# Decoder with two layers on one core: -max of the gated stage as bf16 parts, and new orders in three stages

## The edit

- Gated stage: -max is split into three bf16 parts (rounded, rest rounded, rest of the rest). They lie in memory beside the causal mask on 64 + 3 x 4 partitions, and one bf16 product with a matrix of an identity and head selectors makes mask and -max together, in place of a bf16 mask product over 512 columns and float32 products with 4 rows. The rows go out as three parts and come back by three transfers. GpSimd fills mask and selectors. The context's gate products come before everything else, pair of groups by pair. The query-key product of the next group goes ahead of `attended`, `neg_max` runs two groups ahead, and DVE's loop begins with `weights`.
- Attention: the copy of the transposed cross attention goes from DVE to ACT, after the exponentials; DVE's normalization for self attention moves behind the next `shift`.
- Delta: on PE, ACT, DVE and POOL, steps of the next group's front and the last group's tail move between those of the core; the spikes' transposing copy goes from POOL to ACT.

Attention:

```diff
+    def a_at(g):
+        act.wait_ge(s["at_ps"], g + 1)
+        if g >= 1:
+            act.wait_ge(s["wo_ps"], g)
+        act.activation(attT[:, :, :].rearrange("p b t -> p (b t)"), J[at_fill["at", g, 0] % 2][:, 0:256], ACT.Copy)\
+            .then_inc(s["at"], 1)
...
         if n + 1 in order:
             a_exp(n + 1, 1)
+        if ok(p - 2):
+            a_at(p - 2)
         n = 4 * p + 2
...
             total(n + 1)
-        if ok(p + 2):
-            normed("self", p + 2)
         if p == -1:
             cross_setup()
         if n in order:
             out_cross(p - 1, 0)
-        if ok(p - 2):
-            d_at(p - 2)
         n = 4 * p + 2
         if ok(p + 1):
             d_zv(p + 1, 1)
         if n + 1 in order:
             shift(n + 1)
+        if ok(p + 2):
+            normed("self", p + 2)
         if n in order:
```

Delta (FILLS; then PE, ACT, POOL, DVE):

```diff
-has("ss", it - 1, 0, 1, 2, 3)
+has("ss", it - 1, 0, 1)
 has("k", it + 1, 2, 3)
+has("ss", it - 1, 2, 3)
...
         if core:
             products(it, 0, 1)
+        if front:
+            f_kq("k", it + 1, 2, 3)
+        if core:
+            products(it, 1, 0)
         if tail:
             t_ss(it - 1, 2, 3)
-        if core:
-            products(it, 1, 0)
-        if front:
-            f_kq("k", it + 1, 2, 3)
         if core:
             products(it, 1, 1)
         if front:
             f_kq("q", it + 1, 0, 1)
+        if core:
+            products(it, 2, 0)
+        if front:
             f_cb(it + 1)
-        if core:
-            products(it, 2, 0)
...
+        if core:
+            xw(it, 4, 1)
+            products(it, 5, 1)
         if front:
             f_bk(it + 1, 0, 1)
         if core:
-            xw(it, 4, 1)
-            products(it, 5, 1)
+            ax(it, 5, 0)
         if tail:
             t_ff(it - 1, 2)
+        if core:
+            ax(it, 5, 1)
         if front:
             f_bk(it + 1, 2, 3)
         if core:
-            ax(it, 5, 0)
...
+            values(it, 0)
         if tail:
             t_ff(it - 1, 3)
+        if core:
+            xw(it, 5, 0)
         if ahead:
             f_au(it + 2)
         if core:
-            values(it, 0)
-            xw(it, 5, 0)
+            values(it, 1)
         if tail:
             t_dn(it - 1)
         if core:
-            values(it, 1)
             xw(it, 5, 1)
         if front:
             f_kr(it + 1, 0, 1)
         if core:
             y(it, 0)
             y(it, 1)
+            o(it, 0)
+            o(it, 1)
         if front:
             f_kr(it + 1, 2, 3)
-        if core:
-            o(it, 0)
-            o(it, 1)
...
+    def spikes(g):
+        act.wait_ge(s["spikes_in"], 16 * g)
+        if g >= 2:
+            act.wait_ge(s["cb_ps"], nth_of("cb", g - 2))
+            act.wait_ge(s["al_rd"], nth_of("al", g - 2, 3))
+        act.activation(SPK[g % 2].rearrange("p j (b t) -> p (j b) t", t=S), spk8[:, :, :].rearrange("p t n -> p n t"), ACT.Copy).then_inc(s["spikes"], 1)
...
+        if front:
+            f_kq("k", it + 1, 2, 3)
         if core:
             first_inverse(it, 0)
         if tail:
@@ -2679,7 +2696,6 @@
         if core:
             first_inverse(it, 1)
         if front:
-            f_kq("k", it + 1, 2, 3)
             f_kq("q", it + 1, 0, 1)
             f_cb(it + 1)
...
+            x_out(it, 2, 0)
+            x_out(it, 2, 1)
         if tail:
             t_rstd(it - 1)
         if core:
-            x_out(it, 2, 0)
-            x_out(it, 2, 1)
...
+        if 1 <= it + 2 < NG:
+            spikes(it + 2)
+        if core:
+            w_out(it, 5, 0, 1)
         if tail:
             t_silu(it - 1, 2)
         if core:
-            w_out(it, 5)
+            w_out(it, 5, 2, 3)
+            values(it, 0)
         if tail:
             t_silu(it - 1, 3)
+        if core:
+            x_out(it, 5, 0)
         if ahead:
...
-            values(it, 0)
-            x_out(it, 5, 0)
+            values(it, 1)
         if front:
             f_alpha(it + 1, 0, 1)
         if core:
-            values(it, 1)
             x_out(it, 5, 1)
...
-        if tail:
-            residual(it - 1)
-        if core:
...
+        if tail:
+            residual(it - 1)
+        if core:
...
-        if 1 <= it + 2 < NG:
-            spikes(it + 2)
...
-        if tail:
-            t_y(it - 1)
...
-            turned(it, 2, 0)
         if front:
             f_al(it + 1, 2)
             f_al(it + 1, 3)
         if tail:
-            t_z(it - 1)
+            t_y(it - 1)
         if core:
             masked(it, 4, 1)
             scale(it, 3, 2)
             scale(it, 3, 3)
+            turned(it, 2, 0)
+        if tail:
+            t_z(it - 1)
+        if core:
...
+            turned(it, 4, 0)
         if tail:
             t_hidden(it - 1, 1)
+        if core:
+            masked(it, 6, 1)
         if front:
             f_bk(it + 1, 0, 1)
         if core:
-            turned(it, 4, 0)
-            masked(it, 6, 1)
+            turned(it, 4, 1)
         if tail:
             t_hidden(it - 1, 2)
         if front:
             f_bk(it + 1, 2, 3)
-        if core:
-            turned(it, 4, 1)
```

Gated:

```diff
+M3 = sb("neg_max_parts", [128, 3, 128], BF16, ctx=ctx)
+left = sb("neg_max_left", [128, 128], ctx=ctx)
+low = slice(S, S + 3 * NHX)
+mb = sb("mask_and_max", [128, NT, 128], BF16, ctx=ctx)
+picks = sb("pick_rows", [128, NHX, S], ctx=ctx)
+pick = sb("mask_and_pick", [128, NHX, S], BF16, ctx=ctx)
...
+m_rows = nc.dram_tensor("gated_max_rows", (3, NT * NHX, 128), BF16, kind="Internal").ap()
 
 @block.sync
 def _(sp):
     for g in range(NG):
-        sp.dma_start(cgA[:, g, :], ctxT[g, :, :]).then_inc(s["ctx_in"], 16)
+        sp.dma_start(cgA[:, g, :], ctxT[g, :, :]).then_inc(s[f"ctx_in{g // 2}"], 16)
+    for k in range(3):
+        r = S + k * NHX
+        sp.dma_start(picks[r:r + NHX, :, :], sel[0:NHX, 0:NHX, 0:S]).then_inc(s["picks_in"], 16)
     for g in range(NG):
         sp.dma_start(ctkA[:, g, :, :, :], ctx_tok[g, :, :, :, :]).then_inc(s["ctk_in"], 16)
     sp.dma_start(wF[:, :, :], w_moe1).then_inc(moe1_loaded, 16)
     sp.wait_ge(s["neg_max_rows"], 1)
-    sp.dma_start(m_rows, M[:, :]).then_inc(s["rows_out"], 16)
+    sp.dma_start(m_rows.rearrange("k r t -> r k t"), M3[:, :, :]).then_inc(s["rows_out"], 16)
     sp.wait_ge(s["rows_out"], 16)
-    sp.dma_start(Mh[:, :, :], m_rows.rearrange("(i h) t -> h i t", h=NHX)).then_inc(s["heads_in"], 16)
-    sp.wait_ge(s["heads_in"], 16)
+    for k in range(3):
+        r = S + k * NHX
+        sp.dma_start(mb[r:r + NHX, :, :], m_rows[k, :, :].rearrange("(i h) t -> h i t", h=NHX)).then_inc(s["heads_in"], 16)
+    sp.wait_ge(s["heads_in"], 16 * 3)
...
+    for h in range(NHX):
+        pool.tensor_copy(pick[0:S, h, :], identb[0:S, 0:S])
+    pool.tensor_copy(mb[0:S, :, :].rearrange("p i (b t) -> p (i b) t", t=S),
+                     cmT[0:S, 0:S].unsqueeze(1).to_broadcast([S, 2 * NT, S])).then_inc(s["mask_set"], 1)
+    pool.wait_ge(s["rows_set"], 2)
+    pool.wait_ge(s["mask_set"], 1)
+    pool.wait_ge(s["picks_in"], 16 * 3)
+    pool.tensor_copy(pick[low, :, :], picks[low, :, :]).then_inc(s["mask_set"], 1)
...
+    def ctx_gates(j):
+        if j % 2 == 0:
+            pe.wait_ge(s[f"ctx_in{j // 2}"], 32)
+        for i in range(4):
+            at = (4 * j + i) * 2 * NHX
+            pe.matmul(bank[2][:, at:at + 2 * NHX], cgA[:, j, i * 128:(i + 1) * 128], gw[:, :],
+                      start=j == 0 and i == 0, stop=False, skip_group_check=True)
+
     def gates(j):
         pe.wait_ge(s["z_t"], j + 1)
         for i in range(4):
             at = (4 * j + i) * 2 * NHX
             t = slice(i * 128, (i + 1) * 128)
-            pe.matmul(bank[2][:, at:at + 2 * NHX], cgA[:, j, t], gw[:, :], start=True, stop=False,
-                      skip_group_check=True)
             last = pe.matmul(bank[2][:, at:at + 2 * NHX], zT[:, j, t], col("gates", 0, 2 * NHX), start=False,
...
+    for j in range(NG):
+        ctx_gates(j)
     to_z_t(0)
...
     def neg_max(g):
         pe.wait_ge(s["decay"], NHX * g)
         for half in range(2):
-            pe.matmul(bank[2 + half][:, :], identb[:, :], cmT[:, :], start=True, stop=False,
-                      skip_group_check=True)
             for i in range(2):
                 for par in range(2):
                     last = pe.matmul(bank[2 + half][64 * par:64 * par + 64, i * 256:(i + 1) * 256],
-                                     self_[0:NHX, 2 * half + i, 0:64],
-                                     Mh[:, 4 * g:4 * g + 4, par * S:(par + 1) * S], start=False, stop=True,
+                                     pick[0:low.stop, 2 * half + i, :],
+                                     mb[0:low.stop, 4 * g:4 * g + 4, par * S:(par + 1) * S], start=True, stop=True,
                                      skip_group_check=True)
...
     qk(0)
-    pe.wait_ge(s["heads_in"], 16)
+    pe.wait_ge(s["mask_set"], 2)
+    pe.wait_ge(s["heads_in"], 16 * 3)
     pe.wait_ge(s["rows_read"], 1)
     neg_max(0)
```

(51 more changed lines are left out.)

## What the kernel has to compute

```python
log_fg = jax.nn.log_sigmoid(fg)
cs = jnp.cumsum(log_fg, axis=2)
log_fg_mat = jnp.where(ltr, cs - jnp.swapaxes(cs, 2, 3), -jnp.inf)
log_D = log_fg_mat + jnp.swapaxes(ig, 2, 3)
max_log_D = jnp.max(log_D, axis=-1, keepdims=True)
D = jnp.exp(log_D - max_log_D)
qk = jnp.einsum('bhsd,bhtd->bhst', qh, kh) / jnp.sqrt(jnp.float32(DH))
C = qk * D
normalizer = jnp.maximum(jnp.abs(jnp.sum(C, axis=-1, keepdims=True)), jnp.exp(-max_log_D))
return jnp.einsum('bhst,bhtd->bhsd', C / (normalizer + EPS), vh)
...
x = jnp.concatenate([q, k, v], axis=-1)   # q is the layernorm of x, k and v are the context
ig = x @ igate_kernel + igate_bias
fg = x @ fgate_kernel + fgate_bias
```

## Where the time went without the edit

| | |
|---|---|
| median of 3 runs | 2479.72 us |
| the profiled execution's own time | 2479.78 us, span 2478.0 us |
| busy in the span | PE 1933.1, PEld 1352.0, DVE 1516.9, ACT 1009.2, POOL 752.1 us |
| attention, 40 to 600 us | PE 512.1 of 560, DVE 350.3, ACT 255.0; granted clock 0.93 |
| delta, 1240 to 1940 us | PE 594.7 of 700, DVE 510.0, ACT 368.2, POOL 296.3; granted clock 0.96 |
| gated, gates, 1990 to 2024 us | PE 33.5 of 34; granted clock 0.50; PE idle for 10.7 us before it |
| gated, loop, 2035 to 2125 us | PE 82.4 of 90, DVE 38.7, ACT 34.3; granted clock 0.50 |

### One profiled run, no edit

The page is one execution under the profiler, slowest core; times in us unless marked ns, Lnnn a source line. Parts: engine busy times, 40 slices in busy tenths (PEclk is TensorE's granted clock), DMA queues, the critical chain, the costliest instruction groups (busy, mean ns, idle before and its releaser), DMA issues. The chain is left out here.

```text
span 2478.0 us, 76575 instructions
## 1 busy us (share of the span) xinstructions
PE 1933.1 (78%) x33136; PEld 1352.0 (55%) x33175; DVE 1516.9 (61%) x3258; ACT 1009.2 (41%) x2026; POOL 752.1 (30%) x825
## 2 busy tenths in 40 slices
PE   6998989899768654588898888889888679547674
PEld 4656666666656522155665665656556366435553
DVE  4756565666563368486877768696867124683334
ACT  3544444444323262346464645555544313212221
POOL 0101011111116440254353434363532101106663
PEclk9989898989759877689999999999989755557776
DMA  4000000000021201100000000000000020001114
GB/s 176 11 2 10 10 10 2 6 2 2 8 84 43 66 18 38 43 4 12 8 11 8 12 16 8 12 8 3 8 3 8 16 91 2 22 13 44 43 45 123
DMA packets 42511, 64.95 MB, mean 26 GB/s; under 512 B 5988, under 2 KB 27244, under 8 KB 41412
## 3 DMA queue, kind: packets, MB, share of 16 engines
q1 hardware_dynamic: 35140, 45.62, 5.6%
q0 software_dynamic: 7040, 14.43, 2.1%
HBM read 41.22 MB, written 18.81 MB: 24 GB/s over the span
## 5 line engine op out<-in xcount | busy, mean ns | idle before, releaser
L2768 POOL TENSOR_TENSOR delta_scaled_beta_k<-delta_scaled_beta_k,delta_decays 128x256 f32<-128x256 f32 x160 | 146.3, 936 | 192.6 <-PE bank L2337 192.6
L2897 DVE COPY_PREDICATED delta_neg_a_and_p_t<-delta_level_int,bank 128x512 f32<-128x512 uint8 x192 | 163.8, 921 | 25.0 <-PE bank L2337 19.8
L308 PE MATMUL bank<-attn_w_value_out,attn_z_self_t 128*64 128x512 f32 x512 | 144.7, 680 | 40.4 <-DVE attn_cross_attended_t L720 36.3
L697 POOL TENSOR_TENSOR attn_probs<-attn_probs,attn_row_sum 128x512 f32<-128x512 f32 x64 | 65.4, 1042 | 359.9 <-DVE attn_row_sum L779 359.9
L2337 PE MATMUL bank<-weights_sb,delta_scaled_beta_k 64*64 64x64 f32 x6144 | 120.0, 226 | 41.7 <-POOL delta_scaled_beta_k L2768 15.3
L599 ACT ACTIVATE attn_probs_t<-bank 128x512 f32<-128x512 f32 x128 | 71.3, 595 | 197.7 <-PE bank L407 197.7
L2565 ACT ACTIVATE delta_two_less_ax<-bank 128x512 f32<-128x512 f32 x160 | 86.1, 597 | 145.5 <-PE bank L2358 144.1
L2934 DVE STREAM_TRANSPOSE delta_inverse_t<-delta_inverse 64x512 f32<-64x512 f32 (+1 forms) x192 | 135.4, 705 | 13.2 <-ACT delta_inverse L2571 11.4
L2337 PEld LDWEIGHTS bank<-weights_sb,delta_scaled_beta_k 64*64 64x64 f32 x6144 | 107.5, 140 | 65.4 <-issue 62.3
L299 PE MATMUL bank<-attn_z_self_t,weights_sb 128*128 128x256 f32 x512 | 126.4, 386 | 6.7 <-ACT attn_cross_keys L579 3.0
L764 DVE TENSOR_REDUCE attn_row_max<-bank 128x8 f32<-128x512 f32 x128 | 82.4, 686 | 52.9 <-PE bank L377 28.3
(11 more groups left out here) (540 smaller groups left out, 4839.7 us busy)
## 6 DMA issues: line engine op xcount, KB each, us to landing
weights_sb<-in_w_moe_dram SPq DMA_DIRECT2D x1, 4352.0 KB, 16.5
z_rows<-moe_z_all SPq DMA_DIRECT2D x16, 256.0 KB, 2.4
weights_sb<-moe_outs SPq DMA_DIRECT2D x8, 512.0 KB, 7.1
weights_sb<-in_w_delta_dram SPq DMA_DIRECT2D x1, 2816.0 KB, 9.3
weights_sb<-in_ctx_tok_dram SPq DMA_DIRECT2D x8, 264.0 KB, 5.8
attn_x_channels<-in_x_dram SPq DMA_DIRECT2D x8, 256.0 KB, 3.1
weights_sb<-in_w_self_dram SPq DMA_DIRECT2D x2, 1024.0 KB, 9.1
attn_ctx_channels<-in_ctxT_dram SPq DMA_DIRECT2D x8, 256.0 KB, 2.7
```

What stands on the lines that cost most here:

```text
L308: last = pe.matmul(out_[64 * hh:64 * hh + 64, :], zA[:, g % 2, 64 * b:64 * b + 64], vo[:, hh, 512 * half:512 * half + 512], start=True, st ...
L2768: pool.tensor_tensor(r_[:, :, 0, :], r_[:, :, 0, :], a_[:, :, 1, 0:1].to_broadcast([128, T // (2 * c), c]), ALU.mult)\
L2897: last = dve.copy_predicated(second(AP[:, eo, hps(P), :, :, :].rearrange("p h b i n -> p (h b i) n"), c), m_, two[eo][:, :].rearrange("p ( ...
```

## On the chip

Faster: a run takes 4.9% less time than it did.

Over eight runs of each kernel, the one after takes 2360.16 us (2354.41 to 2364.16) and the one before 2480.75 us: ratio 0.951, 95% interval 0.950 to 0.953. The forecast was 2412 us, with a range of 2382 to 2442. The profiled execution took 2350.1 us, span 2348.3 us. Of the fourteen executions of the kernel before that ran beside the experiments, one took 5705.92 us; it is left out of every ratio.

The account below looks back on a forecast made before the run. The prediction took the kernel as bound by PE almost everywhere. From 2480 us it subtracted 34 for gated, 25 for attention and 9 for delta, giving 2412 us, range 2382 to 2442.

Parts of the forecast that it names:

- Attention: forecast -25: Attention: PE's wait for the copy of the transposed cross attention, 35.6 us over twelve periods, goes, some returning as other waits: -25 us.
- Gated: forecast -34: Gated stage: seven groups at 3.3 us give 23, the first some 4 more, gates 8.5, extra steps +2: -34 us in all.
- The gates: Gated stage: of 13.8 us of context gate products, 8.5 fit into PE's idle time before the first transpose.
- the way to the first -max product: Gated stage: three more DVE steps and three loads for one ahead of that product add 2 us.
- the middle between products in pairs and one by one: Gated loop: eight 256-column products cost 1.1 us overlapping in pairs, 2.1 one by one, saving 2.8 to 3.8 us a group.
- the pair's price: Gated loop: 1.1 us for eight 256-column mask products in a group if they overlap in pairs.
- Delta: forecast -9: Delta: PE's idle time is in small pieces, 10.8 us of it for POOL's scaling; new orders mostly move waits: -9 us.
- The way to the other side: Attention gives nothing as ACT's copy stays late; delta holds PE 5 us longer in eight groups: 2486 us; slower, chance 0.04.

## Looking back

### Why the prediction was wrong

The direction was right; the time is 52 us below the forecast and 22 below its range. One term of the sum, attention's, was mis-sized by a factor of three. The gated stage's was near, and delta's isn't shown.

**Main cause of the outcome.** Of the 120.6 us that the medians differ by, 77 come from attention, shown by the attention part alone in the kernel before (ratio 0.969, 0.966 to 0.972). PE waited 3.0 us for one copy in each of twelve periods. Behind each of the twelve waits its granted clock fell from 1.00 to 0.50 and stayed there for some 7 us of full work. A period went from 40.90 to 34.56 us: 3.0 us of the 6.3 are the wait, 3.3 are products that no longer run at half clock. Another 38 us come from the gated stage, shown by that part alone (ratio 0.984, 0.981 to 0.989).

**Attention: forecast -25, measured -78.** The forecast took the wait's total, 35.6 us, as the most that could be won and took off 10 for waits that would come back. Both steps failed. No wait came back: ACT starts its copy as soon as the transposes are done, and two small waits of 0.2 us for other engines, which were there before, are all that is left in a period. And the wait had a price behind it which the table of waits doesn't show, since PE counts as busy while it works at half clock. The table before gave the sign: a granted clock of 0.93 in a stretch where PE is busy 91% of the time. A clock of either 1.00 or 0.50 that averages 0.93 is at the low level for about 14% of the time, and that time had to follow something. Twelve times 3.0 and twelve times 3.3 make 76 us.

That the wait itself takes the clock down, and not the old order on DVE, was shown by making it again. In the changed kernel, with DVE's new order kept, ACT made the same copy ten times, so that PE waited 3.2 us. The clock fell to 0.52 behind it, a period took 41.1 us, and the kernel 2442.77 us, where a wait that costs only its length would have given 2397. With five copies PE waited 1.1 us, the clock stayed at 1.00, and a period lost 1.35 us, hardly more than the wait. With the old copy on DVE and only the order changed, PE waited 0.8 us and the clock stayed at 1.00 as well. Where between 1.1 and 3.0 us a wait begins to cost the clock wasn't measured. The Trainium skill, in TensorE: Matmul & The Clock Gate, section "HAM oscillation — how this bites in real kernels", describes this pattern for a loop that waits for DMA: the engine turns cold in each turn and pays each time. The traces here agree for a wait on another engine's copy: twelve waits of 3.0 us, twelve falls of the clock.

**Gated: forecast -34, measured -39.** The gates end 8.3 us earlier in the stage (forecast 8.5), and the way to the first -max product is 1.1 us longer (forecast 2). A group takes 7.68 instead of 11.57 us, 3.9 less. The forecast took 3.3, the middle between products in pairs and one by one; mask and -max took 1.0 us for eight products of 256 columns, which is the pair's price, in place of 4.88: that is the 3.9 in full. The idle 0.47 us before the float32 products in the trace before is no pause. The weight loads of the mask product are recorded sixteen times in the stage, its products nine times:

```profile
L3262 PEld LDWEIGHTS bank<-causal_t_sb,ident_bf x16: 102/102/106, 2034.3 to 2114.7; 128*128 128x128 bf16 x16
L3262 PE MATMUL bank<-causal_t_sb,ident_bf x9: 584/606/606, 2036.7 to 2114.7; 128*128 128x512 bf16 x9
```

One of the loads stands right there (at 2054.40 us), so the idle time is a mask product whose record is missing, and the forecast rightly counted two of them in a group. The clock was 0.50 before and after, so durations read before could be used as they stood.

**Delta: forecast -9, not shown.** The two profiled executions differ by 9.0 us in this stage, but five traces with the old order took 945.7 to 953.5 us for it and three with the new one 941.1, 947.2 and 951.4. The means differ by 3 us, less than the spread. PE's wait until DVE had read the decays' products out of their bank (14.1 us) and until ACT had copied those of keys and queries (8.9) went, and its wait for GpSimd's scaling grew from 10.8 to 35.3 us: the new orders moved waits. Which of the moved steps makes the scaling late wasn't tried, and the delta part wasn't run alone. The medians leave some 5 us for delta and the unchanged stages together.

**The way to the other side** (ACT in order, so that the copy comes as late as before) did not happen: with only the copy moved to ACT the kernel took 2396.18 us, 78 below the run beside it, and PE no longer waited for it.

### What to carry to other kernels

Where a stretch's granted clock lies between the two levels, cut one period of it into windows of 1 to 2 us, find where the clock is 0.50, and look at what PE did just before. Here a wait of 3.0 us cost 6.3, and the table of waits shows only the first half. Then it isn't needed to take the whole wait away: shrinking 3.0 us to 0.8 here won 5.35 of 6.34 us a period. In a stage that is bound by PE, a mask and a small float32 correction can go into one bf16 product with the value split into three parts, and products that don't depend on the chain belong in the idle time before it.

### What the runs showed of the hardware that was not expected

- Waits of 3.0 and 3.2 us, once a period, took the clock to 0.50 every time (12 of 12 and 13 of 13), and waits of 0.8 and 1.1 us never did, in the same loop with the same products.
- A busy PE doesn't have to be a fast one. In the gated loop after, from 1945 to 1990 us, PE shows as busy without a gap, and the clock stays at 0.50:

```profile
1945.00:1990.00 45.00, 45.00 (x790) 41.20 (x788) 28.45 (x72) 25.83 (x119) 10.17 (x8) 0.50 0.01 2
```

Most products there are small (float32, 32 or 64 rows, 33 to 64 columns; the mask products are bf16, 76 rows, 256 columns). The Trainium skill, in TensorE: Matmul & The Clock Gate, section "What's actually happening", has a busy PE go to its upper level. The trace differs: 45.0 of 45.0 us busy at 0.50, and the measurement decides. What would lift the clock there wasn't tried.
